# Six tile steps moved behind the queries, and twice as many early score blocks among them

**Trace summary.** How to read it: one execution, slowest core, us unless ns; L and a number is a source line. 1 busy time by engine, 2 the same in 40 slices (tenths; PEclk the granted TensorE clock), 3 DMA queues, 4 the chain that set the end, 5 groups by cost and what they waited for, 6 DMA issues and landing times. The chain is left out here.

```text
span 1428.6 us, 18573 instructions; the slowest of 8 cores (1412.4 to 1428.6 us)
## 1 busy us (share of the span) xinstructions
PE 1212.9 (85%) x6723; PEld 796.1 (56%) x6723; DVE 1006.0 (70%) x1957; ACT 461.6 (32%) x718; POOL 514.4 (36%) x457
## 2 busy tenths in 40 slices
PE   4799989999999969997999999466777875898857
PEld 3475675675766748564666667234454562366622
DVE  3587685685786996378776669578999881677841
ACT  2132231232322312221322222135776790641011
POOL 2343343443444444233343343146445531051200
PEclk9999999999999999999999999888999898898979
DMA  8788989979677556224999946787778867998000
GB/s 226 224 233 189 262 228 237 244 228 264 162 204 187 148 136 192 59 79 116 288 261 277 284 111 177 114 272 257 246 253 281 291 215 196 307 300 262 1 4 5
DMA packets 201482, 286.54 MB, mean 201 GB/s; under 512 B 31592, under 2 KB 132456, under 8 KB 201264
## 3 DMA queue, kind: packets, MB, share of 16 engines
q1 hardware_dynamic: 187712, 259.12, 64.5%
q10 hardware_dynamic: 13680, 26.23, 5.8%
HBM read 219.61 MB, written 65.71 MB: 200 GB/s over the span
## 5 line engine op out<-in xcount | busy, mean ns | idle before, releaser
L335 PE MATMUL banks<-kv_w_hi,kv_ctxT_hi 128*128 128x512 f32 x808 | 339.8, 421 | 26.2 <-POOL kv_ctxT_lo L401 17.3
L335 PE MATMUL banks<-kv_w_hi,kv_ctxT_lo 128*128 128x512 f32 x808 | 320.4, 396 | 0.0
L335 PE MATMUL banks<-kv_w_lo,kv_ctxT_hi 128*128 128x512 f32 x808 | 320.1, 396 | 0.0
L416 POOL TENSOR_TENSOR kv_kn<-kv_kn,kv_ks 128x512 f32<-128x512 f32 (+1 forms) x101 | 105.9, 1049 | 380.7 <-DVE kv_kn L465 380.7
L335 PEld LDWEIGHTS banks<-kv_w_hi,kv_ctxT_hi 128*128 128x128 f32 x808 | 154.5, 191 | 91.3 <-issue 62.9
L394 ACT CAST kv_k<-kv_r 128x512 bf16<-128x512 f32 (+1 forms) x101 | 62.1, 615 | 384.5 <-DVE kv_r L473 384.5
L401 POOL TENSOR_TENSOR kv_ctxT_lo<-kv_ctxT,kv_ctxT_hi 128x512 fp32r<-128x512 f32 (+1 forms) x101 | 131.2, 1299 | 146.1 <-ACT kv_ctxT_hi L371 146.1
L335 PEld LDWEIGHTS banks<-kv_w_hi,kv_ctxT_lo 128*128 128x128 f32 x808 | 154.1, 191 | 35.9
L335 PEld LDWEIGHTS banks<-kv_w_lo,kv_ctxT_hi 128*128 128x128 f32 x808 | 154.9, 192 | 28.2 <-issue 1.0
L1663 POOL TENSOR_TENSOR ca_values<-ca_values,ca_v_scale_inv 128x1088 f32<-128x1088 f32 (+1 forms) x48 | 118.6, 2475 | 116.0 <-DMA ca_values<-v_d 105.8
L457 DVE TENSOR_TENSOR kv_kn<-banks,kv_bias 128x512 f32<-128x512 f32 (+1 forms) x101 | 69.3, 686 | 106.2 <-PE banks L335 105.8
(11 more groups left out here) (400 smaller groups left out, 1899.2 us busy)
## 6 DMA issues: line engine op xcount, KB each, us to landing
kv_ctxT<-ctxT SPq DMA_DIRECT2D x50, 512.0 KB, 10.9
v_d<-kv_values SPq DMA_DIRECT2D x25, 1024.0 KB, 8.9
kA_d<-kv_k SPq DMA_DIRECT2D x50, 512.0 KB, 8.4
common<-ctxT SPq DMA_DIRECT2D x24, 1024.0 KB, 16.9
common<-ctx ACTq DMA_DIRECT2D x48, 512.0 KB
common<-kA_d SPq DMA_DIRECT2D x48, 512.0 KB, 6.0
ca_values<-v_d SPq DMA_DIRECT2D x40, 544.0 KB, 5.5
kB_d<-kv_k SPq DMA_DIRECT2D x25, 512.0 KB, 10.8
```

Source lines behind the costliest of these rows:

```text
L335: last = self.env.nc.tensor.matmul(bank, a[:, c, :], b[:, c, f], start=c == 0 and m == 0, stop=c == ND - 1 and m == 2)
L416: nc.gpsimd.tensor_tensor(heads, heads, repeat(self.ks[j % 2][0:n, 0, :].rearrange("p (h a) -> p h a", a=1), 2, HD), ALU.mult).then_inc(se ...
```

**Timings so far.**

| | before |
|---|---|
| median of 3 runs | 1432.99 us |
| profiled execution | 1430.31 us |
| its span on the slowest core (core 4) | 1428.6 us |
| spans of the 8 cores | 1412.4 to 1428.6 us |
| TensorE busy | 1212.9 us (85%) |
| VectorE busy | 1006.0 us (70%) |
| ScalarE, GpSimd busy | 461.6 us, 514.4 us |
| HBM read and written | 219.61 MB, 65.71 MB |

**Task.**

```python
q = (x @ Wq + bq).reshape(1, B * N, H, hd)
kv = (cond @ Wkv + bkv).reshape(1, -1, 2, H, hd)
k, v = (kv[:, :, 0], kv[:, :, 1])
q = _fq_sym(q * scale, axis=-1)         
k = _fq_sym(k, axis=-1)
v = _fq_sym(v, axis=2)
attn = softmax(einsum('bhqd,bhkd->bhqk', q, k))
attn = _fq_unsigned(attn, axis=-1)
out = einsum('bhqk,bhkd->bhqd', attn, v)
```

**Change tried.** The expert stage gets 14 tile steps and the query stage 14 (before 20 and 8). The early score blocks become 24 (before 12) and are spread over the last eight tile steps, three behind each. The loads of ranges 3, 4 and 5 are issued between the last tile steps, each behind a wait for the key groups stored so far. The waits for the last stores, and the load of range 6, move to the head of the queue of the cross attention, and the semaphores of the stores live on until that stage's end. The three value loads come behind range 6, then ranges 0 and 1 of pair two. The cross attention has 3 chunks left ahead of its loop (1 of pair one, 2 of pair two), and the matmuls of the value scales stand behind the third of them.

```diff
-        EARLY_EVENTS = 2
+        EARLY_EVENTS = 8
...
-        wq, bq = carve(env.common[:, loads.EARLY * BANK:KEYS], (ND, D), (D,))
+        wq, bq = carve(env.common[:, KEYS - (ND + 1) * D:KEYS], (ND, D), (D,))
...
-                for j in events:
+                for j in events[:-5]:
                     kv.sync(sp, j)
-                loads.go_on(sp, range(loads.RING, loads.STORED_EARLY))
-                kv.sync_stored(sp, kv.EVENTS)
-                loads.go_on(sp, range(loads.STORED_EARLY, loads.RING + loads.EARLY_RANGES))
+                for n, j in enumerate(events[-5:]):
+                    kv.sync(sp, j)
+                    if n < 3:
+                        r = loads.RING + n
+                        assert loads.RANGES[r][1] <= kv.sync_stored(sp, j) * P
+                        loads.go_on(sp, range(r, r + 1))
...
-    SHARES = [59, 16, 20, KeysValues.EVENTS - 95]
+    SHARES = [59, 16, 14, KeysValues.EVENTS - 89]
...
-        kv = KeysValues(env, ctx)
+        kv = loads.kv = KeysValues(env, ctx)
...
-    EARLY_RANGES = 3
-    STORED_EARLY = 5
+    EARLY_RANGES = 6
...
-    SCALE_AT = EARLY_CH + 1
+    SCALE_AT = EARLY_CH
...
-    env.sems += loads.sems
+    kv = loads.kv
+    env.sems += loads.sems + kv.k_stored + kv.v_stored
...
+                    kv.sync_stored(sp, kv.EVENTS)
+                    loads.load_keys(sp, RING + 3)
                     for n in range(V_RING):
                         load_values(n)
+                    for n in range(RING + 4, RING + loads.EARLY_RANGES):
+                        loads.load_keys(sp, n)
...
-                            if g == SCALE_AT + 2:
+                            if g == AHEAD - 1:
                                 pe.wait_ge(built, 1)
                                 pe.wait_ge(diag_ready, 1)
```

More of the change, by code:

```diff
@@ L248, in __init__ @@
         self.hi_ready, self.r1_ready, self.mid_ready, self.lo_ready = sem("hi_ready"), sem("r1_ready"), sem("mid_ready"), sem("lo_ready")
-        self.k_stored, self.v_stored = [sem("k_stored0"), sem("k_stored1")], [sem("v_stored0"), sem("v_stored1")]
+        self.k_stored, self.v_stored = ([env.nc.alloc_semaphore(f"kv_{n}_stored{i}") for i in range(2)] for n in "kv")
         self.v_maxed, self.step = sem("v_maxed"), sem("step")
```

**Estimate beforehand.** TensorE was taken to bound the kernel until the last tile step. Terms of -18 and +20 us summed to about +2, giving 1435 us, range 1423 to 1447, the same within 2% at 0.93.

**After the run.** Change in run time: +2.0%.

The changed kernel took 1464.35 us (median of 6 runs, 1461.21 to 1525.84), the kernel before 1439.7 us beside it (median of 6, 1430.58 to 1486.78). The ratio is 1.020, with a 95% interval of 1.0157 to 1.0243; it leaves out runs in which one die ran at a lower clock.

A forecast was written before the change was run, and what follows sets the result against it.

The forecast's parts named there:

- a tile step costs the same on either side of the queries: Expert and query stages: a tile step costs TensorE about 6.1 us in either, so moving six brings nothing by itself.
- The blocks among the steps: Last tile steps: twelve more score blocks, 0.43 us of TensorE and 0.61 of VectorE each, coupled by two banks, cost 8 to 9 us.
- The seam: Between last value store and first exponential: idle time and score chunks go, waits for the last store, scales and ranges return.
- 18 us to go: Seam: about 11 us of idle time, as the stage no longer ends on the store, plus 7 of score chunks.
- 8 us back for the last store and the scales: Cross attention's prelude: pair one's last range waits for the last store, value scales stand behind pair two's first range; 8 us.
- 3 us for late ranges: End of the query stage: range loads waiting for fresh stores hold TensorE once or twice, 3 us.
- the 7 us of the forecast: Cross attention's prelude: six double chunks of scores leave it, 1.22 us of VectorE each, saving 7 us.
- The way to slower that the forecast named: Beside the experts: weights arrive late, TensorE waits 20 us; with a seam 8 us worse, 1463 us. Slower by over 2%: 0.05.

**Why the prediction was wrong.**

The forecast was 1435 us, the same within 2%, as a sum of about +2 us. Measured were 1464.35 us, a ratio of 1.020.

**The step that failed: a tile step costs the same on either side of the queries, so moving six of them brings nothing.** The six steps are the main cause of the loss. With the six steps moved and nothing else, the kernel took 1453.9 us, 1.0118 of before. From the first load of the experts to the first exponential of the cross attention (mean of 8 cores) that kernel was 17 us slower, of the 28.5 us (290.9 against 262.4) that the whole change lost. The forecast read 40 of 40 us busy beside the experts, divided by 185 matmuls, and took the 6.1 us of a step as the price in both places. But a full TensorE was full because of those steps: they were what it did while the router's chain, the copies and the loads ran. Taken away, six steps gave back 26.8 us (4.5 each) and bared a wait of 3.3 us for the router and one of 2.5 us (before, 0.7) for the last copy. Put behind the experts, they cost 44.4 us (7.4 each). There VectorE's maximum of four tiles (3.8 us) fell in right behind the queries' chain, and TensorE waited 3.7 us for it.

**The clock, which the sum did not have.** Around the experts and queries of the kernel with the steps alone, the granted clock fell from 1.00 to about 0.50 (1.2 GHz) after such waits: 8 matmuls started in 3 us against 15. From the first load of the experts to the last value store, the length times one minus the granted clock was 3.0 us before and 13.5 us with the steps alone; idle time rose from 8.1 to 18.1 us. The two overlap in part, and some of the clock loss stood at 0.81, with no wait ahead of it. Two small mends of that kernel bear this out in the stretches, and not in the time. With the four-tile maximum moved ahead of the queries' chain, the stretch from the first load of the queries to the last value store fell from 91.0 to 85.3 us, of which some 2 us can be a difference between executions. With a step put back at the router, the expert stretch fell from 149.9 to 146.5, though the waits for the weights' loads grew from 1.8 to 3.9 us. The mean span of the 8 cores fell by 6 to 7 us with either, but the slowest core stayed at 1.0113 and 1.0116 of before, against 1.0118. Together the two stretches account for 7 to 9 of the 17 us. How the rest divides was not isolated.

**The blocks among the steps: 8 to 9 us forecast for twelve more, about right.** With steps moved and blocks added, the query stretch was 12.8 us longer than with the steps alone (103.8 against 91.0). Some sixteen blocks had come ahead of the last value store, where before it was one at most, 0.43 us of TensorE each, so 7 us are work. The coupling through two banks was foreseen as well, and a third bank took the wait for the copies from 10.1 to 0.5 us on two cores, and the stretch to 99.0. So coupling cost 5 us net and work 7, in all 0.8 us a block; twelve would be 10 us. The blocks were not run without the moved steps, so their share is a difference between two kernels.

**The seam, from the last value store to the first exponential: 18 us to go, 8 us back for the last store and the scales, 3 us for late ranges, so 7 us won.** Measured, it won 0.5: this is the second step that was off. The stage did begin sooner (22.4 to 13.1 us behind the last value store), but its first exponential came 8.8 us later behind its start (25.5 against 16.7). If the score chunks that left the head of the stage were worth the 7 us of the forecast, the new order there cost about 16 us, twice the 8 that were allowed for. The late ranges ahead of the stage had their size: TensorE waited 2.5 us for them in the mean of the 8 cores. The last store was waited for until 6.5 us into the stage, TensorE waited 8.9 and 6.3 us for the last range of pair one and the first of pair two, and at the lower clock the two chunks of pair two and the scales' matmuls were slower. Moving the wait for the stores alone gave 1.0019 of before (0.9994 to 1.0044): the idle time at the seam was a wait for a landing, and it moved with its work. With the scales ahead of pair two, the exponential came 5.9 us sooner behind the stage's start (1457.29 us, 1.0172 of before).

**The way to slower that the forecast named** was weights arriving late, with 20 us of waiting beside the experts. The outcome was on that side, but by another path. In the mean of the 8 cores TensorE's waits for weights were 1.7 us, none before, and 3.9 where the router's wait was mended.

So 17 us of the steps (forecast 0) and 11 of the blocks (8 to 9), with a seam that came out even (7 won), make the 28. The 11 are the 12.8 of the query stretch less 1.4 by which the expert stretches of the two kernels differ.

**What to carry to other kernels.**

Work that fills an engine's waits is cheap where it stands and full price elsewhere. Before moving it, list the chains that it covers, and count what they bare, not the busy share, which is 100% because of the filler. A wait on TensorE like the ones here, of about 3 us, should be priced with a stretch at half clock that may follow it, and a long operation that comes every few steps needs its place looked up after any shift of the steps. An idle gap that ends on a store's landing is won only if what follows does not need the stored data.

**What the runs showed of the hardware.**

Not every such wait was followed by the half clock. With the steps alone, core 2, then core 3, around the same load of weights:

```profile
771.00:774.00 3.00, 0.17 (x2) 0.17 (x4) 0.58 (x1) 0.62 (x1) 1.67 (x2) 1.00 0.94 267
774.00:777.00 3.00, 3.00 (x16) 0.89 (x14) 0.00 (x0) 0.00 (x0) 0.00 (x0) 1.00 0.98 282
```

```profile
768.00:771.00 3.00, 0.16 (x1) 0.00 (x0) 1.28 (x3) 0.62 (x1) 2.20 (x2) 1.00 1.02 347
771.00:774.00 3.00, 2.93 (x10) 0.97 (x12) 0.00 (x0) 0.00 (x0) 0.00 (x0) 0.70 0.96 293
```

Core 2 waited 3.4 us and kept 1.00; core 3 waited 2.9 us and fell to 0.70 in the mean of the next 3 us.

The clock has a level between the two as well. With the steps alone, core 0, in the expert stage, TensorE fully busy ahead of it:

```profile
708.00:711.00 3.00, 3.00 (x16) 1.59 (x16) 2.67 (x6) 0.62 (x1) 1.14 (x2) 1.00 1.10 348
711.00:714.00 3.00, 3.00 (x14) 0.73 (x10) 0.00 (x0) 0.37 (x1) 1.06 (x1) 0.83 1.11 177
...
720.00:723.00 3.00, 3.00 (x15) 2.60 (x14) 2.62 (x6) 0.59 (x1) 0.00 (x0) 0.81 0.89 173
```

No wait stands ahead of this fall, unlike those to 0.50. The Trainium skill, "TensorE: Matmul & The Clock Gate", Part 1, states a peak-current limiter that takes a die to 13/16 of the clock (81.2%) when several of its cores run dense matmuls; the 0.81 of these rows agrees. That it takes the whole die does not agree: later in the same execution core 3 was granted 0.81 from 846 to 852 us, while core 0, of the same die, stayed at 1.00 from 831 to 861. From the first load of the queries to the last value store core 3 lost 12.3 us to a lower clock and core 0 lost 4.5. The time goes by the slowest core, which may be why a gain of 6 us in the mean of the cores hardly showed in it; that was not tested.
